# Four mixers, one image per core: residual, leaky convolution and attention output of the third stage summed in PSUM by TensorE

## The chip, the cores and the metric

The program runs on one Trainium2 chip with eight NeuronCores. Each core works on one image of the batch of eight, with no exchange between the cores. The metric is the device time in microseconds of the slowest core in one execution; lower is better.

## What is computed

x has shape 8 x 96 x 32 x 32. Four residual stages follow one another, each on a group-normalised x (`_gn`: 32 groups of 3 channels). The first two are attentions with 8 heads over 1024 pixels, the last a depthwise convolution. The change lies in the third, the mixing stage, and in the first steps of the fourth:

```python
h = r * (x_fwd + x_bwd) * 0.5                 # two scans over the pixels
mu = jnp.mean(h, -1, keepdims=True)
var = jnp.mean((h - mu) ** 2, -1, keepdims=True)
hn = (h - mu) * jax.lax.rsqrt(var + 1e-05) * ln_g + ln_b
out_g = jnp.einsum('btc,dc->btd', hn, Wo)
...
y = jnp.where(y > 0, y, 0.01 * y)             # y: 3x3 convolution of x with a batch norm
return out_g * gamma_g + y * gamma_s
...
x = x + _L2_conv_ref(_gn(x), ...)
x = x + _L3_conv_ref(_gn(x), ...)
```

gamma_g and gamma_s are one gain per channel.

## The kernel before

An image lies in SBUF as 96 channels (partitions) x 1024 pixels. PSUM banks hold 512 fp32 values, so most work comes in two halves of 512 pixels (`HALVES`). The program has two blocks with a barrier between them: the first holds both attentions, the second `rwkv` (the mixing stage) and `depthwise`. Every engine has a list of instructions in the order in which the code was written, and semaphores tie the lists together; there is no scheduler.

**The mixing stage.** VectorE runs the two scan directions: `scan(peak, ...)` (L1129), `f1` (L1142), scans of `bb` and `aa`, products, and at the end, by halves, `h` (L1208). TensorE makes the products with the weights (L974), subtracts and adds by identity matmuls (L980, L1006), and puts the nine taps of the convolution into the PSUM region `ps_conv` (L998). ScalarE takes the convolution out with its batch norm (`take_conv`, L1075) and adds a per-channel constant to x (L1098, semaphore `x_shifted`).

**Its end**, on which all turns. For each half of h, TensorE multiplies 128 pixels at a time of h with `turn_mix` (L1038): the identity beside the centred output weights with ln_g in them. That gives, pixels on the partitions, h itself (for the variance) and the mixed output, in `ps_turned`. VectorE takes statistics (`bn_stats` L1214, `bn_aggr` L1217). Behind the first half it makes the leaky ReLU of the whole convolution (L1221), behind the second x + gamma_s * leaky (L1226, `x_mixed`). ScalarE takes the square root (L1117); VectorE inverts it and improves it by a Newton step (L1229 to L1233), scales the mixed output (`normed`, L1237). TensorE transposes that back to channels on the partitions (L1046, into `ps_out`), and VectorE adds it to x with gamma_g (L1243, `x_final`).

**The norm of the next stage** (`Norm`) waits for `x_final`: `bn_stats` of each half of x (L76), `bn_aggr` (L78), one more instruction (L79, `chan_done`), and then a matmul on TensorE that averages over groups (L103), which VectorE waits for (L83).

**Filler.** `keep_clock` (L144) issues bf16 matmuls on a tile of zeros whose results nobody reads. There are ten (`WARM_TURN`) between L1038 and L1046, ten behind L1046, and four more in front of L103 (`WARM_NORM[3]` is (4, 8)). They stand in TensorE's list like any instruction, so what follows waits for them:

```python
            keep_clock(pe, warm, ps_turned[0][:, 0, :], WARM_TURN)
...
    def tensor(self, pe, group, unused, group_avg_in=None):
        keep_clock(pe, self.warm, unused, self.warmth[0])
        ...
        pe.wait_ge(self.chan_done, self.turn + 1)
        pe.matmul(group, self.group_avg, self.moments[:], start=True, stop=True).then_inc(self.group_done, 1)
```

In the trace an fp32 matmul has two records; a bf16 matmul and a transpose have one each.

Of the kernel before, what the change touches and what calls it, by code (L numbers as in the profile page):

```python
# [18 lines left out]
P = 128  # L19
# [28 lines left out]
class Norm:  # L48
# [5 lines left out]
    def __init__(self, turn, scratch, x, mean, rstd, group_avg, eps, warm, warmth, sems):  # L54
# [847 lines left out]
WARM_TURN = 10  # L902
# [5 lines left out]
def rwkv(nc, tag, bufs, x, mean, rstd, norm, x_ready, weights, const, eps, warm, cols, set_states, states, sems, prefetch):  # L908


    with ExitStack() as ctx:
# [6 lines left out]
        def both(name, shape):  # L918
# [16 lines left out]
        normed = sb("normed", [P, CHUNKS, C])  # L935
        regions = [ps(f"region{i}") for i in range(4)]
# [31 lines left out]
        def tensor(pe):  # L968
# [18 lines left out]
            product(ps_v, weights["v"]).then_inc(S["v_done"], 1)  # L987
            product(ps_f2[0], weights["k"], stop=False)
# [25 lines left out]
            less(ps_f2[1], after(peak, 1)).then_inc(D["f2_arg"][1], 1)  # L1014
            product(ps_ahead, weights["k"], stop=False)
# [4 lines left out]
            pe.wait_ge(S["ln_g_in"], 1)  # L1020
# [20 lines left out]
            keep_clock(pe, warm, ps_out[:, 0, :], WARM_TURN)  # L1041

            for i in range(HALVES):
                pe.wait_ge(S["normed"], i + 1)
                for c in range(CHUNKS_HALF):
                    ins = pe.transpose(ps_out[0:C, i, c * P:(c + 1) * P], normed[:, i * CHUNKS_HALF + c, :], const["ident"])  # L1046
                ins.then_inc(S["back"], 1)
            keep_clock(pe, warm, ps_turned[0][:, 0, :], WARM_TURN)

        def scalar(act):  # L1050
# [66 lines left out]
            act.activation(std[:], moments[:, :, 1], ACT.Sqrt, bias=eps[:, 0:1]).then_inc(S["std_done"], 1)  # L1117

        def vector(dve):
# [16 lines left out]
            dve.tensor_scalar(turn_mix[:, C:], weights["o"], cols["ln_g"], None, ALU.mult).then_inc(S["ln_g_in"], 1)  # L1136
            dve.wait_ge(S["k_done"], 1)
            for d in range(DIRECTIONS):
# [4 lines left out]
                                         op0=ALU.add, op1=ALU.subtract).then_inc(D["f1_arg"][d], 1)  # L1143

# [39 lines left out]
            for i in range(HALVES):  # L1184
# [13 lines left out]
            done(dve.scalar_tensor_tensor(out=num[0][:], in0=num[0][:], scalar=-0.5, in1=whole(ps_den[1]), op0=ALU.mult,  # L1198
                                          op1=ALU.mult))
# [11 lines left out]
            for i in range(HALVES):  # L1211
# [34 lines left out]
        def gpsimd(pool):  # L1246
            set_states(pool)
# [554 lines left out]
```

## Time and profile before

| | |
|---|---|
| median of 3 runs | 392.77 us (392.04 to 394.51) |
| the profiled execution | 393.25 us |
| span of its slowest core, core 0 | 391.2 us |
| spans of the other cores | 385.3 to 388.9 us |
| TensorE busy | 349.3 us (89%) |
| VectorE busy | 303.2 us (77%) |
| ScalarE busy | 205.2 us (52%) |
| GpSimd busy | 46.9 us (12%) |

The span runs from a core's first to its last instruction; the execution's own time is 2.05 us more. Names in the rows: PE is TensorE, PEld its weight loads, DVE VectorE, ACT ScalarE, POOL GpSimd, `l_region` any of the stage's PSUM regions, `l_psum` a bank of the fourth stage, `x_sb` x, `l_e`, `l_f`, `l_num` tiles of the scans. The granted clock is the share of 2.4 GHz that TensorE was given: 1.00 is 2.4 GHz and 0.50 is 1.2 GHz. The second block begins at 304.8 us of core 0's span, the fourth stage at some 361 us.

### The profile page before, as it was taken

The numbers are of one execution on the slowest core, as the hardware profiler recorded it, in microseconds if no ns is written. First come the engines' busy times: TensorE is split into PE (matmuls) and PEld (weight loads), VectorE is DVE, ScalarE is ACT, GpSimd is POOL, SyncE is SP. The second block draws the span as 40 slices with busy tenths as digits, with TensorE's granted clock in tenths as the row PEclk, the third lists the DMA queues.
The fourth block names the chain that finished last, engine by engine and source line by source line (L and its number), as shares of the span: only waits on it lengthen the run. The fifth ranks groups of instructions, "written<-read, shape, count | busy, mean of one in ns | idle before, by whom it ended". The sixth has DMA issues, their size and how long they took to land. (4 is left out here: it accounts for less than half of the span.)

```text
span 391.2 us, 7130 instructions; the slowest of 8 cores (385.3 to 391.2 us)
## 1 busy us (share of the span) xinstructions
PE 349.3 (89%) x2881; PEld 161.4 (41%) x2887; DVE 303.2 (77%) x554; ACT 205.2 (52%) x251; POOL 46.9 (12%) x81
## 2 busy tenths in 40 slices
PE   7998999999989799998998999999896799979993
PEld 2455333333333253564554333333332333335683
DVE  4576999999970538787678999999912499998882
ACT  2362777876778224402444776777774369630311
POOL 7960000000000000175000000000000300000000
PEclk9999999999999699999999999999998699996998
DMA  7297000000010010000692000000000999910001
GB/s 187 51 240 169 3 0 3 3 1 3 4 34 15 0 42 3 0 0 3 157 230 46 1 3 3 1 3 2 3 3 2 102 123 124 122 14 0 2 3 42
DMA packets 42824, 17.04 MB, mean 44 GB/s; under 512 B 38344, under 2 KB 40040, under 8 KB 42792
## 3 DMA queue, kind: packets, MB, share of 16 engines
q1 hardware_dynamic: 42456, 16.32, 24.9%
q8 instruction: 22, 0.36, 0.4%
q10 hardware_dynamic: 336, 0.27, 0.3%
q14 instruction: 10, 0.08, 0.1%
HBM read 6.96 MB, written 0.68 MB: 20 GB/s over the span
## 5 line engine op out<-in xcount | busy, mean ns | idle before, releaser
L476 DVE TENSOR_REDUCE l_maxima<-l_banks 128x1 f32<-128x512 f32 x256 | 162.0, 679 | 13.6 <-PE l_banks L304 11.9
L451 ACT ACTIVATE l_probs<-l_scores 128x1024 f32<-128x1024 f32 x128 | 127.8, 1025 | 46.4 <-PE l_scores L328 46.4
L340 PE MATMUL l_banks<-l_probs,v_ext_sb 128*32 128x256 f32 x1024 | 81.4, 391 | 0.3 <-ACT l_weighed L445 0.3
L328 PE MATMUL l_scores<-q_swapped_sb,k_swapped_sb 64*128 64x512 f32 x138 | 54.1, 454 | 4.3 <-DMA q_swapped_sb<-l_shift 2.9
L304 PE MATMUL l_banks<-k_stack_sb,q_stack_sb 64*128 64x512 f32 x128 | 50.4, 456 | 0.7 <-DVE k_stack_sb L470 0.7
L304 PE MATMUL l_banks<-k_swapped_sb,q_swapped_sb 64*128 64x512 f32 x128 | 49.8, 454 | 0.2
L328 PE MATMUL l_scores<-q_stack_sb,k_stack_sb 64*128 64x512 f32 x118 | 47.4, 459 | 2.5 <-ACT l_probs L451 2.5
L340 PEld LDWEIGHTS l_banks<-l_probs,v_ext_sb 128*32 128x32 f32 x1024 | 20.4, 108 | 41.7 <-ACT l_probs L451 23.9
L328 PEld LDWEIGHTS l_scores<-q_swapped_sb,k_swapped_sb 64*128 64x128 f32 x138 | 21.7, 184 | 30.6 <-issue 22.3
L563 POOL TENSOR_TENSOR two_heads_sb<-l_turned,l_inv 128x96 f32<-128x96 f32 x16 | 5.6, 349 | 215.0 <-DVE l_inv L509 215.0
L328 PEld LDWEIGHTS l_scores<-q_stack_sb,k_stack_sb 64*128 64x128 f32 x118 | 18.6, 184 | 30.2 <-issue 18.0
L504 DVE STREAM_TRANSPOSE l_turned<-l_weighed 128x256 f32<-128x256 f32 x16 | 7.0, 437 | 25.9 <-ACT l_weighed L445 25.9
L304 PEld LDWEIGHTS l_banks<-k_stack_sb,q_stack_sb 64*128 64x128 f32 x128 | 20.1, 184 | 6.9 <-issue 4.3
L304 PEld LDWEIGHTS l_banks<-k_swapped_sb,q_swapped_sb 64*128 64x128 f32 x128 | 20.3, 184 | 2.3 <-issue 1.3
L736 PE MATMUL samp_samples<-img_sb,samp_wx 128*128 128x288 f32 x64 | 17.3, 415 | 0.7 <-DVE samp_weighed L862 0.5
L879 POOL TENSOR_TENSOR samp_six<-samp_weighed 128x576 f32<-128x576 f32 x8 | 11.8, 1478 | 38.7 <-DVE samp_weighed L862 38.7
L998 PE MATMUL l_region<-l_xhat_sb,w_conv_sb 128*96 128x512 f32 x36 | 15.9, 592 | 0.0
L1320 PE MATMUL l_psum<-rows_t_sb,toeplitz_sb 128*32 128x32 f32 x576 | 14.5, 255 | 1.5 <-issue 1.1
L1320 PEld LDWEIGHTS l_psum<-rows_t_sb,toeplitz_sb 128*32 128x32 f32 x576 | 13.6, 134 | 2.7 <-issue 2.7
L862 DVE TENSOR_TENSOR samp_weighed<-samp_samples,samp_wy 128x576 f32<-128x576 f32 x16 | 11.8, 755 | 3.2 <-PE samp_samples L736 3.0
L736 PEld LDWEIGHTS samp_samples<-img_sb,samp_wx 128*128 128x128 f32 x64 | 11.5, 189 | 6.6 <-issue 2.5
L144 PE MATMUL l_region<-warm_sb 128*128 128x512 bf16 x30 | 11.0, 533 | 3.5 <-PEq L1401 3.3
(261 smaller groups left out, 448.5 us busy)
## 6 DMA issues: line engine op xcount, KB each, us to landing
toeplitz_sb<-taps_rows SPq DMA_DIRECT2D x4, 1152.0 KB, 21.0
q_swapped_sb<-q_stack_sb SPq DMA_DIRECT2D x16, 256.0 KB, 5.5
k_swapped_sb<-k_stack_sb SPq DMA_DIRECT2D x16, 256.0 KB, 5.9
w_conv_sb<-conv SPq DMA_DIRECT2D x1, 432.0 KB, 6.6
x_quads_sb<-xhat_sb SPq DMA_DIRECT2D x4, 96.0 KB
out<-x_sb SPq DMA_DIRECT2D x2, 192.0 KB, 2.1
w_sb<-w SPq DMA_DIRECT2D x2, 144.0 KB, 5.2
proj_sb<-proj SPq DMA_DIRECT2D x16, 18.0 KB
```

The costliest lines, as they stand in the source:

```text
L144: pe.matmul(bank, warm[:, 0:P], warm[:], start=True, stop=True)
L304: pe.matmul(ring[r % RING][:], rows(0, h)[:, c * P:(c + 1) * P], rows(1, h)[:, half(i)], start=True, stop=True).then_inc(S["ring_filled"], 1)
L328: ins = pe.matmul(scores[u % 2][:, i, :], rows(1, h)[:, c * P:(c + 1) * P], rows(0, h)[:, half(i)], start=True, stop=True)
L340: ins = pe.matmul(pv[32 * j:32 * j + 32, 0:QUARTER], v_ext[:, c, h, :], probs[:, u % PROBS, j * QUARTER:(j + 1) * QUARTER], start=(c == 0) ...
L451: act.activation(probs[:, u % PROBS, :], scores[u % 2][:].rearrange("p i n -> p (i n)"), ACT.Exp).then_inc(S["exp_done"], 1)
L476: ins = dve.tensor_reduce(maxima[:, h % 2, c, i:i + 1], ring[r % RING][:], AX.X, ALU.max)
L504: dve.transpose(turned[h % 2][:], weighed[h % 2][:]).then_inc(S["pv_turned"], 1)
L736: ins = pe.matmul(samples[two][:, g, 0:WINDOW * GROUP_DIM].rearrange("p (r c) -> p r c", c=GROUP_DIM), wx[:, t * P:(t + 1) * P], img[:, tw ...
L862: dve.tensor_tensor(weighed[t % 2][:, :, two * 2:two * 2 + 2].rearrange("p r g c -> p g r c"), samples[two][:, :, 0:WINDOW * GROUP_DIM].re ...
L879: pool.tensor_tensor(six[i][:], weighed[i][:, 0:WINDOW // 2], weighed[i][:, WINDOW // 2:], ALU.add).then_inc(S["six_done"], 1)
L998: ins = pe.matmul(ps_conv[0:C, i, :].rearrange("p (y x) -> p y x", x=W), weights["conv"][:, t, :], rows, start=(t == 0), stop=(t == 8), sk ...
L1320: ins = pe.matmul(batch(m)[32 * k:32 * k + 32, cc, :], toeplitz[:, 32 * k + c, s, :], rows_t[:, k, 4 * s:4 * s + H, c], start=(cc == 0 and ...
```

## The change

Four things are altered. TensorE now makes the new x as a sum in `ps_out`: x by an identity matmul, the leaky convolution by a diagonal matrix with gamma_s, and on top the scaled output. That last one was a transpose and is now an ordinary matmul against the identity, since it adds to what lies in PSUM. gamma_g moves into `turn_mix`: a matmul of ones with diag(gamma_g) lays gamma_g out along a row, and VectorE multiplies it in. VectorE no longer makes x + gamma_s * leaky, nor the last sum; its leaky ReLU comes in halves. The next norm's `bn_stats` reads `ps_out` as soon as a half is there, and ScalarE copies each half of `ps_out` to x behind that; the fourth stage's normalisation of x waits for both copies (`x_taken`). The filler between L1038 and L1046 goes from ten to two, with two more in front of L1038.

```diff
@@ class Norm
         self.chan_done, self.group_done, self.var_done, self.std_done, self.link, self.normed = tuple(sems)
+        self.halves = lambda h: x[:, half(h)]
+        self.half_seen = None
+
+    def read_from(self, halves, half_seen):
+
+        self.halves, self.half_seen = halves, half_seen
+
+    def seen(self, h):
+
+        return (self.half_seen, h + 1) if h < HALVES - 1 else (self.link, self.turn * self.LINKS + 1)
...
-            ins = dve.bn_stats(stats[:, h, :], x[:, half(h)])
+            ins = dve.bn_stats(stats[:, h, :], self.halves(h))
+            if h < HALVES - 1 and self.half_seen is not None:
+                ins.then_inc(self.half_seen, 1)
...
-WARM_TURN = 10
+WARM_TURN, WARM_H, WARM_MIXED = 10, 2, 2
...
@@ rwkv, tensor(pe)
             product(ps_v, weights["v"]).then_inc(S["v_done"], 1)
+            pe.wait_ge(S["gains_set"], 3)
+            pe.matmul(gamma_row, all_ones[:], gamma_g[:], start=True, stop=True).then_inc(S["gamma_row_done"], 1)
             product(ps_f2[0], weights["k"], stop=False)
...
+            pe.wait_ge(S["ln_g_in"], 1)
             product(ps_ahead, weights["k"], stop=False)
...
             convolve(EARLY_TAPS + 1, HALVES * 9)
+            pe.wait_ge(S["sums_read"], 1)
+            pe.wait_ge(S["x_shifted"], 1)
+            for i in range(HALVES):
+                pe.matmul(ps_out[0:C, i, :], const["ident"][0:C, 0:C], x[:, half(i)], start=True, stop=False, skip_group_check=True)
             pe.wait_ge(S["gate_done"], 1)
+            keep_clock(pe, warm, ps_turned[0][:, 0, :], WARM_H)
...
-            keep_clock(pe, warm, ps_out[:, 0, :], WARM_TURN)
+            for i in range(HALVES):
+                pe.wait_ge(S["leaky_done"], i + 1)
+                pe.matmul(ps_out[0:C, i, :], gamma_s[:], leaky[:, half(i)], start=False, stop=False, skip_group_check=True)
+            keep_clock(pe, warm, ps_conv[:, 0, :], WARM_MIXED)
 
             for i in range(HALVES):
                 pe.wait_ge(S["normed"], i + 1)
                 for c in range(CHUNKS_HALF):
-                    ins = pe.transpose(ps_out[0:C, i, c * P:(c + 1) * P], normed[:, i * CHUNKS_HALF + c, :], const["ident"])
+                    ins = pe.matmul(ps_out[0:C, i, c * P:(c + 1) * P], normed[:, i * CHUNKS_HALF + c, :], const["ident"],
+                                    start=False, stop=True, skip_group_check=True)
                 ins.then_inc(S["back"], 1)
             keep_clock(pe, warm, ps_turned[0][:, 0, :], WARM_TURN)
@@ rwkv, scalar(act)
             act.activation(std[:], moments[:, :, 1], ACT.Sqrt, bias=eps[:, 0:1]).then_inc(S["std_done"], 1)
+            for i in range(HALVES):
+                act.wait_ge(*next_norm.seen(i))
+                act.activation(x[:, half(i)], ps_out[0:C, i, :], ACT.Copy).then_inc(S["x_final"], 1)
@@ rwkv, vector(dve)
-            dve.tensor_scalar(turn_mix[:, C:], weights["o"], cols["ln_g"], None, ALU.mult).then_inc(S["ln_g_in"], 1)
...
+                if d == 0:
+                    dve.wait_ge(S["gamma_row_done"], 1)
+                    dve.scalar_tensor_tensor(out=turn_mix[:, C:], in0=weights["o"], scalar=cols["ln_g"], in1=gamma_row,
+                                             op0=ALU.mult, op1=ALU.mult).then_inc(S["ln_g_in"], 1)
...
-                if i == 0:
-                    dve.wait_ge(S["conv_out"], HALVES)
-                    dve.scalar_tensor_tensor(out=leaky[:], in0=conv[:], scalar=LEAK, in1=conv[:], op0=ALU.mult, op1=ALU.max
-                                             ).then_inc(S["leaky_done"], 1)
-                else:
-                    dve.wait_ge(S["leaky_done"], 1)
-                    dve.wait_ge(S["x_shifted"], 1)
-                    dve.scalar_tensor_tensor(out=x[:], in0=leaky[:], scalar=cols["gamma_s"], in1=x[:], op0=ALU.mult, op1=ALU.add
-                                             ).then_inc(S["x_mixed"], 1)
+                dve.wait_ge(S["conv_out"], i + 1)
+                dve.scalar_tensor_tensor(out=leaky[:, half(i)], in0=conv[:, half(i)], scalar=LEAK, in1=conv[:, half(i)],
+                                         op0=ALU.mult, op1=ALU.max).then_inc(S["leaky_done"], 1)
...
-            dve.wait_ge(S["x_mixed"], 1)
-            for i in range(HALVES):
-                dve.wait_ge(S["back"], i + 1)
-                dve.scalar_tensor_tensor(out=x[:, half(i)], in0=ps_out[0:C, i, :], scalar=cols["gamma_g"], in1=x[:, half(i)],
-                                         op0=ALU.mult, op1=ALU.add).then_inc(S["x_final"], 1)
@@ rwkv, gpsimd(pool)
             set_states(pool)
+            pool.memset(all_ones[:], 1.0).then_inc(S["gains_set"], 1)
+            for gain, name in ((gamma_g, "gamma_g"), (gamma_s, "gamma_s")):
+                pool.tensor_tensor(gain[:], const["ident"][0:C, 0:C], cols[name].broadcast_to([C, C]), ALU.mult
+                                   ).then_inc(S["gains_set"], 1)
@@ rwkv, its end
+        next_norm.read_from(lambda h: ps_out[0:C, h, :], S["half_seen"])
         return {"tensor": tensor, "scalar": scalar, "vector": vector, "gpsimd": gpsimd, "sync": sync}, [
-            (S["x_final"], i + 1) for i in range(HALVES)], (S["h_done"], HALVES)
+            (S["back"], i + 1) for i in range(HALVES)], (S["x_final"], HALVES), (S["h_done"], HALVES)
@@ depthwise, vector(dve)
             norm.vector(dve, psum[-2][0:C, 0:2], x_ready)
             dve.wait_ge(*rows_zero)
+            dve.wait_ge(*x_taken)
```

**TensorE, end of the mixing stage, before:**

```order
L998 MATMUL l_region<-l_xhat_sb,w_conv_sb 96x512 x15
L1038 MATMUL l_region<-l_turn_mix,l_h 128x192 x8
L144 MATMUL l_region<-warm_sb 128x512 x10
L1046 MATMUL l_region<-consts_sb,l_normed 96x128 x8
L144 MATMUL l_region<-warm_sb 128x512 x10
L144 MATMUL l_psum<-warm_sb 128x512 x4
L103 MATMUL l_psum<-gn_moments_sb,consts_sb 96x2
```

**TensorE, the same place, now** (names as above; `l_leaky` with `l_gamma_s` is the diagonal matmul, `x_sb` with `consts_sb` the identity matmul of x):

```order
L1014 MATMUL l_region<-l_xhat_sb,w_conv_sb 96x512 x15
L1053 MATMUL l_region<-x_sb,consts_sb 96x512 x2
L156 MATMUL l_region<-warm_sb 128x512 x2
L1059 MATMUL l_region<-l_turn_mix,l_h 128x192 x8
L1064 MATMUL l_region<-l_leaky,l_gamma_s 96x512 x2
L156 MATMUL l_region<-warm_sb 128x512 x2
L1070 MATMUL l_region<-consts_sb,l_normed 96x128 x8
L156 MATMUL l_region<-warm_sb 128x512 x10
L156 MATMUL l_psum<-warm_sb 128x512 x4
L115 MATMUL l_psum<-gn_moments_sb,consts_sb 96x2
```

Two identity matmuls and two fillers stand where there was nothing between the convolution and the turning of h; two diagonal matmuls and two fillers stand where ten fillers were. Behind the matmuls of `l_normed` nothing moved: fourteen fillers, then the group matmul.

**VectorE, from the leaky ReLU to the fourth stage's norm, before** (`l_moments` are mean and variance of 128 pixels each, `gn_stats_sb` the statistics of the next norm):

```order
L1221 SCALAR_TENSOR_TENSOR l_leaky<-l_conv 96x1024
L1214 BN_STATS l_stats<-l_region 128x6 x4
L1217 BN_AGGR l_moments<-l_stats 128x2 x4
L1226 SCALAR_TENSOR_TENSOR x_sb<-l_leaky,vectors_sb,x_sb 96x1024
L1229 RECIPROCAL l_scale<-l_std 128x8
L1230 TENSOR_SCALAR l_var<-l_moments,eps_sb 128x8
L1231 TENSOR_TENSOR l_square<-l_scale 128x8
L1232 TENSOR_TENSOR l_square<-l_square,l_var 128x8
L1233 SCALAR_TENSOR_TENSOR l_scale<-l_square,l_scale 128x8
L1237 TENSOR_TENSOR l_normed<-l_region,l_scale 128x384 x2
L1243 SCALAR_TENSOR_TENSOR x_sb<-l_region,vectors_sb,x_sb 96x512 x2
L76 BN_STATS gn_stats_sb<-x_sb 96x6 x2
```

**VectorE, the same place, now:**

```order
L1252 SCALAR_TENSOR_TENSOR l_leaky<-l_conv 96x512
L1246 BN_STATS l_stats<-l_region 128x6 x4
L1249 BN_AGGR l_moments<-l_stats 128x2 x4
L1252 SCALAR_TENSOR_TENSOR l_leaky<-l_conv 96x512
L1255 RECIPROCAL l_scale<-l_std 128x8
L1256 TENSOR_SCALAR l_var<-l_moments,eps_sb 128x8
L1257 TENSOR_TENSOR l_square<-l_scale 128x8
L1258 TENSOR_TENSOR l_square<-l_square,l_var 128x8
L1259 SCALAR_TENSOR_TENSOR l_scale<-l_square,l_scale 128x8
L1263 TENSOR_TENSOR l_normed<-l_region,l_scale 128x384 x2
L86 BN_STATS gn_stats_sb<-l_region 96x6 x2
L90 BN_AGGR gn_moments_sb<-gn_stats_sb 96x2
```

The 1024-wide L1221 and L1226 became two of 512 (L1252), the pair at L1243 is gone, and the next norm's statistics follow the scaling at once and read `l_region`.

**VectorE, start of the mixing stage, before:**

```order
L1133 TENSOR_SCALAR l_xhat_sb<-x_sb,mean_sb,rstd_sb 96x32x32
L1135 COPY l_turn_mix<-consts_sb 96x96
L1136 TENSOR_SCALAR l_turn_mix<-w_sb,vectors_sb 96x96
L1129 SCALAR_TENSOR_TENSOR l_peak_sb<-vectors_sb,l_region 96x1024
L1142 SCALAR_TENSOR_TENSOR l_f<-l_peak_sb,vectors_sb 96x1024
L1129 SCALAR_TENSOR_TENSOR l_peak_sb<-vectors_sb,l_region 96x1024
L1142 SCALAR_TENSOR_TENSOR l_f<-l_peak_sb,vectors_sb 96x1024
```

**VectorE, the same place, now:**

```order
L1161 TENSOR_SCALAR l_xhat_sb<-x_sb,mean_sb,rstd_sb 96x32x32
L1163 COPY l_turn_mix<-consts_sb 96x96
L1157 SCALAR_TENSOR_TENSOR l_peak_sb<-vectors_sb,l_region 96x1024
L1169 SCALAR_TENSOR_TENSOR l_f<-l_peak_sb,vectors_sb 96x1024
L1173 SCALAR_TENSOR_TENSOR l_turn_mix<-w_sb,vectors_sb,l_region 96x96
L1157 SCALAR_TENSOR_TENSOR l_peak_sb<-vectors_sb,l_region 96x1024
L1169 SCALAR_TENSOR_TENSOR l_f<-l_peak_sb,vectors_sb 96x1024
```

The 96x96 instruction that makes the second half of `l_turn_mix` moved from ahead of the first scan of `l_peak_sb` to between the first `l_f` and the second scan, and reads PSUM.

## Rows read from the trace of the kernel before

**Rows 1.** The slowest of the eight cores, its span and mean granted clock.

```profile
core 0: 391.2 us, clock 0.967
```

**Rows 2.** Chain of waits in order of time, core 0: start us, us, what.

```profile
352.12 2.92 PE l_region L1038 x8
...
355.27 3.64 PE l_region L144 x9
...
358.92 1.10 PE l_region L1046 x8
360.02 2.16 PE l_region L144 x10
362.18 0.86 PE l_psum L144 x4
```

**Rows 3.** Windows, core 0: us, busy PE, PEld, DVE, ACT, POOL; PEclk, DMA, GB/s.

```profile
348.00:350.00 2.00, 0.21 (x1) 0.00 (x0) 1.93 (x4) 0.78 (x1) 0.00 (x0) 1.00 0.00 0
350.00:352.10 2.10, 1.69 (x8) 1.27 (x8) 2.07 (x5) 0.00 (x0) 0.00 (x0) 0.87 0.04 12
352.10:355.10 3.00, 2.92 (x8) 2.70 (x10) 2.18 (x10) 0.00 (x0) 0.76 (x4) 0.50 0.00 0
355.10:358.30 3.20, 3.03 (x8) 1.10 (x8) 3.03 (x14) 0.30 (x1) 0.00 (x0) 0.50 0.00 0
358.30:363.10 4.80, 4.79 (x28) 2.52 (x27) 4.04 (x8) 0.00 (x0) 0.00 (x0) 0.99 0.00 0
312.40:352.10 39.70, 36.73 (x92) 14.30 (x90) 39.13 (x33) 25.19 (x30) 0.00 (x0) 0.99 0.99 96
```

**Rows 4.** Timeline of TensorE, core 0: start us, us, engine, line, operation.

```profile
335.17 13.04 PE L998 MATMUL l_region<-l_xhat_sb,w_conv_sb 128*96 128x512 f32 x30
350.29 4.76 PE L1038 MATMUL l_region<-l_turn_mix,l_h 96*128 96x192 f32 x16 [2.08 <-DVE l_h L1208]
...
362.88 0.27 PE L103 MATMUL l_psum<-gn_moments_sb,consts_sb 96*96 96x2 f32 x2
```

**Rows 5.** Timeline of VectorE and, last row, ScalarE, core 0, end of the mixing stage.

```profile
351.38 0.69 DVE L1208 SCALAR_TENSOR_TENSOR l_h<-l_newton,l_num 96x512 f32<-96x512 f32 x1
...
353.11 1.19 DVE L1221 SCALAR_TENSOR_TENSOR l_leaky<-l_conv 96x1024 f32<-96x1024 f32 x1
355.09 0.76 DVE L1214 BATCH_NORM_STATS2 l_stats<-l_region 128x6 f32<-128x96 f32 x4 [0.79 <-PE l_region L1038]
355.88 0.38 DVE L1217 BATCH_NORM_AGGREGATE l_moments<-l_stats 128x2 f32<-128x6 f32 x4
356.17 1.25 DVE L1226 SCALAR_TENSOR_TENSOR x_sb<-l_leaky,vectors_sb,x_sb 96x1024 f32<-96x1024 f32 x1
357.34 0.19 DVE L1229 RECIPROCAL l_scale<-l_std 128x8 f32<-128x8 f32 x1
...
358.30 1.02 DVE L1237 TENSOR_TENSOR l_normed<-l_region,l_scale 128x384 f32<-128x384 f32 x2
359.67 1.41 DVE L1243 SCALAR_TENSOR_TENSOR x_sb<-l_region,vectors_sb,x_sb 96x512 f32<-96x512 f32 x2 [0.35 <-PE l_region L1046]
361.00 1.27 DVE L76 BATCH_NORM_STATS2 gn_stats_sb<-x_sb 96x6 f32<-96x512 f32 x2
...
362.55 0.21 DVE L79 SCALAR_TENSOR_TENSOR gn_moments_sb<-gn_moments_sb 96x1 f32<-96x1 f32 x1
...
356.36 0.30 ACT L1117 ACTIVATE l_std<-l_moments,eps_sb 128x8 f32<-128x8 f32 x1 [7.33 <-DVE l_moments L1217]
```

**Rows 6.** Lines L1046 and L396: duration ns, first and last start us, forms.

```profile
L1046 PE MATMUL l_region<-consts_sb,l_normed x8: 272/273/312, 358.9 to 359.7; 128*96 128x128 f32 x8
...
L396 PE MATMUL l_scores<-w_sb,xhat_sb x16: 275/275/350, 28.5 to 30.3; 128*128 128x96 f32 x16
```

**Rows 7.** Timeline of VectorE, core 0, start of the mixing stage.

```profile
309.45 0.26 DVE L1136 TENSOR_SCALAR l_turn_mix<-w_sb,vectors_sb 96x96 f32<-96x96 f32 x1
312.42 2.28 DVE L1129 TENSOR_TENSOR_SCAN l_peak_sb<-vectors_sb,l_region 96x1024 f32<-96x1024 f32 x1 [2.71 <-PE l_region L974]
```

More of the change, by code:

```diff
@@ L905, with rwkv @@
 DIRECTIONS = 2
-def rwkv(nc, tag, bufs, x, mean, rstd, norm, x_ready, weights, const, eps, warm, cols, set_states, states, sems, prefetch):
+def rwkv(nc, tag, bufs, x, mean, rstd, norm, next_norm, x_ready, weights, const, eps, warm, cols, set_states, states, sems, prefetch):
     with ExitStack() as ctx:
@@ L935, in rwkv @@
         normed = sb("normed", [P, CHUNKS, C])
+        gamma_s, gamma_g, all_ones = (sb(n, [C, C]) for n in ("gamma_s", "gamma_g", "all_ones"))
         regions = [ps(f"region{i}") for i in range(4)]
@@ L940, in rwkv @@
         ps_den = [regions[2], regions[0]]
+        gamma_row = ps_ahead[0:C, 0, 0:C]
         names = ("xhat_ready", "k_done", "ku_out", "v_done", "r_done", "v_out", "gate_done", "gate_kept", "small_done", "ln_g_in",
                  "turn_mix_done", "shift_done", "x_shifted", "conv_done", "conv_out", "leaky_done", "common_done", "log_done",
-                 "inverse_done", "h_done", "x_mixed", "turned", "var_done", "std_done", "normed", "back", "dve_link",
-                 "table_loaded", "x_final")
+                 "inverse_done", "h_done", "sums_read", "turned", "var_done", "std_done", "normed", "back", "dve_link",
+                 "table_loaded", "x_final", "half_seen", "gains_set", "gamma_row_done")
         S = {n: sems(f"{tag}_{n}") for n in names}
@@ L1019, in tensor @@
             pe.wait_ge(D["f2_done"][1], 1)
-            pe.wait_ge(S["ln_g_in"], 1)
             pe.matmul(ps_small[0:C, 0, 0:C], const["chan_centre"], turn_mix[:, C:], start=True, stop=True)
@@ L1197, in vector @@
             dve.wait_ge(D["num_done"][0], 1)
-            done(dve.scalar_tensor_tensor(out=num[0][:], in0=num[0][:], scalar=-0.5, in1=whole(ps_den[1]), op0=ALU.mult,
-                                          op1=ALU.mult))
+            dve.scalar_tensor_tensor(out=num[0][:], in0=num[0][:], scalar=-0.5, in1=whole(ps_den[1]), op0=ALU.mult,
+                                     op1=ALU.mult).then_inc(S["sums_read"], 1)
+            dve.wait_ge(S["sums_read"], 1)
             dve.wait_ge(D["num_link"][1], 2)
@@ L1268, with depthwise @@
 TURNED_DVE = (0,)
-def depthwise(nc, tag, xhat, rows_t, x, mean, rstd, norm, x_ready, set_rows, rows_zero, ident, warm, toeplitz, toeplitz_in, last_taps, shift_t, out, stored, sems):
+def depthwise(nc, tag, xhat, rows_t, x, mean, rstd, norm, x_ready, x_taken, set_rows, rows_zero, ident, warm, toeplitz, toeplitz_in, last_taps, shift_t, out, stored, sems):
     with ExitStack() as ctx:
@@ L1696, in program @@
         weights = {n: w2[0:C, k] if n == "o" else w2[:, k] for k, n in enumerate(W2)}
-        mixing, x_ready, h_ready = rwkv(
-            nc, "l2", mix, x, mean, rstd, norm("l2", 2, 0), None, {**weights, "conv": w2_conv}, const, eps,
+        mixing_norm, last_norm = norm("l2", 2, 0), norm("l3", 3, 1)
+        mixing, x_ready, x_taken, h_ready = rwkv(
+            nc, "l2", mix, x, mean, rstd, mixing_norm, last_norm, None, {**weights, "conv": w2_conv}, const, eps,
             warm, cols, set_states, (states_set, 2 + DIRECTIONS), sems, load_toeplitz)
@@ L1710, in set_rows @@
             pool.memset(rows_t[:, :, REACH // 2 + DW_ROWS:, :], 0.0).then_inc(rows_zero, 1)
-        last = depthwise(nc, "l3", rows, rows_t, x, mean, rstd, norm("l3", 3, 1), x_ready, set_rows, (rows_zero, 1),
+        last = depthwise(nc, "l3", rows, rows_t, x, mean, rstd, last_norm, x_ready, x_taken, set_rows, (rows_zero, 1),
                          const["ident"], warm, toeplitz, toeplitz_in, last_taps, shift[:, 0:1], out, stored, sems)
```

## The prediction, made before the changed kernel ran

> **What bounds the kernel now.** I first read which core ends last: core 0 with 391.2 us [rows 1]. The execution took 393.25 us, 2.05 us around the span, and is 0.48 us above the median of 392.77. Then I read where the change lies and what sets the time there. VectorE is busy 39.13 of the 39.70 us from the first scan to the last piece of h [rows 3], so in that stretch whatever VectorE gets in addition is paid. Behind h the chain of waits changes to TensorE and stays there [rows 2]: the second half of h is turned in 2.92 us, then come fillers until 358.92 us, the transposes (1.10 us), and 2.16 + 0.86 us of fillers. The group matmul follows at 362.88 us [rows 4].
>
> The windows tell why turning is slow. TensorE had 1.00 until it ran out of work behind the convolution; it then waited 2.08 us for h [rows 4]. Within the first half's turning the grant falls: eight records take 1.69 us at 0.87, the next eight 2.92 us at 0.50, and 0.50 stays until about 358.3 us [rows 3]. That is 1.2 GHz instead of 2.4 GHz. VectorE runs nearly beside this chain: at 355.09 us its second statistics begin as the turning ends, and they lead through x + gamma_s * leaky (1.25 us), the small steps from 357.34 and the scaling at 358.30 us to the transposes [rows 5]. Shortening one of the two alone would gain nothing, as the fillers end at 358.92 us too. So I follow both.
>
> **The change, part by part, on core 0.**
>
> *Start of the stage.* The 96x96 instruction of `turn_mix` took 0.26 us in a wait of 2.71 us for the product of k, so removing it gives nothing [rows 7]. Its successor stands between two scans, where nothing hides it. Nearest rows: that 0.26 us, and 0.19 us for one of four statistics of 96 elements from PSUM (0.76 / 4) [rows 5]. Ends: 0.1 (pipelined) and 0.3 us, or nothing if a later wait took it up; but only 0.57 us of the long stretch are not busy. I take **+0.20**. It waits for the row of gamma_g; that matmul stands behind the product of v, which ScalarE takes before the first `f1` is done, and GpSimd's three small instructions have the 2.71 us wait as cover. TensorE's two short records delay what is behind them by some 0.2 us, which its waits for scans take up. All else shifts with VectorE.
>
> *Ahead of h.* TensorE's convolution of 30 records takes 13.04 us, 0.43 each, and ends at 348.2 us [rows 4]. Two identity matmuls are four such records, 1.72 us, and two fillers 2 x 0.216 = 0.43 us (2.16 / 10 [rows 2]). They end at some 350.4 us, where h is due at 350.29 + 0.20. Their waits are over by then: x was shifted far ahead, and the last reader of `ps_out` is a VectorE product six instructions before the end of h. If they ran 0.2 us over, the first half would be turned that much later, and VectorE needs it only at 352.0. So they cost nothing and fill the 2.08 us gap, and I expect 1.00 to stay.
>
> *Turning the second half.* At 1.00 eight records take at most the first half's 1.69 us, at the low level 2.92. From 352.12 it ends by 353.6 to 353.8. VectorE in the meantime makes half of the leaky ReLU: from 353.11, 0.69 us by the nearest 96x512 row (L1208), to 353.80 [rows 5]. The second statistics thus start at 353.75 instead of 355.09: **-1.34** (ends -1.2 and -1.45).
>
> *Behind the second statistics.* 1.25 us of x + gamma_s * leaky become 0.69 us for half a leaky ReLU: **-0.56**. The square root doesn't take its place: it ended at 356.66, 1.57 us behind the start of the statistics, while the leaky half ends at 355.88 - 355.09 + 0.29 + 0.69 = 1.77 us behind it [rows 5]. The small steps and the scaling keep their length, so the way back could begin at 358.92 - 1.34 - 0.56 = 357.02 us. TensorE by then has more to do: the first diagonal pair after 353.80 (0.86 us), the second after 353.75 + 1.77 = 355.52, to 356.4, two fillers to 356.8. That leaves 0.2 us.
>
> *The way back.* A transpose is one record each, 0.11 us apart (8 from 358.9 to 359.7 us); an fp32 matmul of similar shape has two, also 0.11 us apart (16 from 28.5 to 30.3 us, L396) [rows 6]. 16 records instead of 8: **+0.88**. Ends: 0, if pairs hide in one another, and +1.7 at 0.16 us a record, as in eight records in 1.3 to 1.7 us of the turning [rows 3]. I take the nearest, L396.
> A rule speaks against this step. The Trainium skill, "TensorE: Matmul & The Clock Gate", section "Terms", says that transpose mode makes fp32 four times faster; by it the plain matmuls would take four times the transposes' time, not twice. That is a rival below.
>
> *The tail.* VectorE's last sum (1.41 us for both halves) goes, and statistics are taken straight from PSUM. From the second of them to the end of L79 it was some 1.2 us (361.6 to 362.76), so VectorE is ready some 1.4 us after the way back [rows 5]. But fourteen fillers stand between it and the group matmul, 2.16 + 0.86 = 3.02 us, as before [rows 2, 4]. They were level with VectorE before (362.88 against 362.76) and now end 1.6 us later than it: **0**, and the gain of the removed sum is given away. ScalarE's two copies of x, and the new wait of the fourth stage for them, lie beside the fillers: two activations below 0.8 us each, due well ahead of the root that ScalarE does next; only normalising x is queued behind that wait.
>
> Sum: +0.20 - 1.34 - 0.56 + 0.88 = **-0.82 us**. From the execution's own 393.25 that is 392.4; against the median, 392.77 - 0.82 = 391.95, rounded **392.0 us**. With all ends taken the likeliest case reaches from 390.9 to 393.0. A measurement here tells about 1% from no change: 388.8 and 396.7 us.
>
> **Rivals.**
>
> 1. *The clock falls later, over the way back and the fillers (slower).* TensorE's work now comes in pieces: gaps of 0.5 us before the second half of h, 0.2 to 0.5 before the first diagonal pair, 0.8 before the second. If the grant went to 0.50 there and stayed for the 6 us for which it stayed low in rows 3, 1.76 us of the way back and 3.02 of fillers would double (+4.8), and the second diagonal pair and its fillers would be 0.7 late: 392.0 + 5.5 = 397.5 us. It makes the kernel slower by over 1% only if all fourteen fillers are in it. For it: one gap of 2.08 us was enough before. Against it: no gap is half as long now.
> 2. *The clock falls where it fell.* Then turning ends at 355.09 again, and TensorE's four diagonal records at the low level take 3.4 us, to 358.6, and the fillers 0.85, to 359.4: 0.5 late instead of 1.9 early, with +0.88 and +0.20: 392.77 + 1.6 = 394.4 us. For it: the wait between the two halves remains. Against: the wait ahead, after which it fell, is filled.
> 3. *Transposes are four times as fast.* 8 x 4 x 0.11 = 3.5 instead of 1.76 us: 392.0 + 1.76 = 393.7 us. The Trainium skill's rule on transposes, cited above, is of this kind. For it: nothing in the trace shows these operands in both forms. Against: 0.11 us per record and two records in L396.
> 4. *The fillers behind the way back don't decide.* If they were drained by the time the statistics are ready, the chain would go through VectorE, 1.6 us earlier: 390.4 us. For it: before, VectorE was only 0.12 us short of deciding. Against: their number and place are the same, and they start later than before relative to VectorE's work.
>
> **How the numbers follow.** The forecast has 0.75, rival 1 0.04, rival 2 0.07, rival 3 0.08, rival 4 0.06. The range goes from rival 4's 390.4 to 394.0, which holds the forecast with its ends, rival 3 and the runs' own scatter (392.04 to 394.51) and leaves out rival 1 and most of rival 2. Faster by over 1% needs 4 us, which no case gives: 0.03 for what I don't see. Slower by over 1%: rival 1 and a little, 0.05. Within 1%: 0.92.
>
> **What would show each step.** In the profile after: the grant at 1.00 from the convolution to the group matmul (or 0.50, rivals 1 and 2); the turning as sixteen records at 0.16 us; some 0.2 us between the first `f1` and the second scan; half leaky ReLUs of 0.69 us with the second statistics right behind the first; sixteen records of the way back over 1.8 us (3.5: rival 3); the group matmul 3.02 us behind it with VectorE's L91 done 1.6 us earlier (rival 4: right behind L91). From the last piece of h to the group matmul it was 362.88 - 352.07 = 10.8 us; I expect 9.8. Wrong I would be if the way back started later than 5.2 us behind h, or if a gap opened on VectorE between the scans.

## The result, and the profile after

Over 20 runs each, the changed kernel took 391.84 us (median) and the kernel before 393.75 us. The ratio of the changed kernel to the one before is 0.9961, with a 95% interval of 0.9943 to 0.9980; it leaves out one execution of each kernel, 407.58 and 415.34 us, that fell in a slower state of the chip. That is 1.5 us less, or 0.8 to 2.2 us. The forecast was 392.0 us and 0.82 us less.

The profile after is of another execution, in which core 0's second block began some 4 us earlier than in [rows 2]. So I compare intervals within a core. I read core 0 again; it isn't the slowest this time (core 5 is, 388.4 us), but between its scans and the group matmul all eight cores agree to 0.02 us. Timeline of TensorE, core 0, kernel after; it answers to [rows 2] and [rows 4]:

```profile
344.13 1.88 PE L1053 MATMUL l_region<-x_sb,consts_sb 96*96 96x512 f32 x4
345.85 0.60 PE L156 MATMUL l_region<-warm_sb 128*128 128x512 bf16 x2
346.28 1.56 PE L1059 MATMUL l_region<-l_turn_mix,l_h 96*128 96x192 f32 x8
348.20 1.57 PE L1059 MATMUL l_region<-l_turn_mix,l_h 96*128 96x192 f32 x8 [0.36 <-DVE l_h L1240]
349.86 1.10 PE L1064 MATMUL l_region<-l_leaky,l_gamma_s 96*96 96x512 f32 x2
351.61 1.10 PE L1064 MATMUL l_region<-l_leaky,l_gamma_s 96*96 96x512 f32 x2 [0.65 <-DVE l_leaky L1252]
352.54 0.60 PE L156 MATMUL l_region<-warm_sb 128*128 128x512 bf16 x2
353.05 1.99 PE L1070 MATMUL l_region<-consts_sb,l_normed 128*96 128x128 f32 x16
354.87 2.32 PE L156 MATMUL l_region<-warm_sb 128*128 128x512 bf16 x10
357.03 1.03 PE L156 MATMUL l_psum<-warm_sb 128*128 128x512 bf16 x4
357.89 0.25 PE L115 MATMUL l_psum<-gn_moments_sb,consts_sb 96*96 96x2 f32 x2
```

The 2.08 us wait ahead of h is filled, and both halves are turned in 1.56 us, where the second took 2.92 us. The way back now has sixteen records. Behind it stand the fourteen fillers as before. The windows of core 0 after (us, busy PE, PEld, DVE, ACT, POOL; PEclk, DMA, GB/s) answer to [rows 3]: the grant is 1.00 where it was 0.50.

```profile
346.20:348.20 2.00, 1.65 (x10) 1.27 (x8) 1.97 (x5) 0.00 (x0) 0.00 (x0) 1.00 0.02 4
348.20:349.80 1.60, 1.57 (x8) 1.27 (x8) 1.56 (x9) 0.00 (x0) 0.77 (x4) 1.00 0.00 0
349.80:353.05 3.25, 2.54 (x7) 0.69 (x7) 3.07 (x17) 0.30 (x1) 0.00 (x0) 1.00 0.00 0
```

Timeline of VectorE, core 0 after, from the last piece of h; it answers to [rows 5]:

```profile
347.46 0.69 DVE L1240 SCALAR_TENSOR_TENSOR l_h<-l_newton,l_num 96x512 f32<-96x512 f32 x1
...
349.15 0.65 DVE L1252 SCALAR_TENSOR_TENSOR l_leaky<-l_conv 96x512 f32<-96x512 f32 x1
349.81 0.76 DVE L1246 BATCH_NORM_STATS2 l_stats<-l_region 128x6 f32<-128x96 f32 x4
...
355.07 0.69 DVE L86 BATCH_NORM_STATS2 gn_stats_sb<-l_region 96x6 f32<-96x512 f32 x1 [0.18 <-PE l_region L1070]
355.80 0.20 DVE L90 BATCH_NORM_AGGREGATE gn_moments_sb<-gn_stats_sb 96x2 f32<-96x12 f32 x1
356.04 0.21 DVE L91 SCALAR_TENSOR_TENSOR gn_moments_sb<-gn_moments_sb 96x1 f32<-96x1 f32 x1
358.18 0.15 DVE L95 COPY mean_sb<-l_psum 96x1 f32<-96x1 f32 x1 [1.93 <-PE l_psum L115]
```

h ends at 348.15. VectorE has its statistics at 356.25 (356.04 + 0.21) and then waits 1.93 us for a matmul that starts at 357.89. In the old form VectorE was done at 362.76 and the matmul started at 362.88.

The 96x96 instruction stands alone between the first `f1` and the second scan, which begins 3.75 us after the first where it was 3.52 us before (315.94 against 312.42). Timeline of VectorE, core 0 after:

```profile
308.28 2.28 DVE L1157 TENSOR_TENSOR_SCAN l_peak_sb<-vectors_sb,l_region 96x1024 f32<-96x1024 f32 x1 [2.36 <-PE l_region L988]
...
311.80 0.30 DVE L1173 SCALAR_TENSOR_TENSOR l_turn_mix<-w_sb,vectors_sb,l_region 96x96 f32<-96x96 f32 x1
312.03 2.28 DVE L1157 TENSOR_TENSOR_SCAN l_peak_sb<-vectors_sb,l_region 96x1024 f32<-96x1024 f32 x1
```

Counted from the end of h, core 0, in us:

| | before | after |
|---|---|---|
| second statistics begin | 3.02 | 1.66 |
| way back begins | 6.85 | 4.90 |
| last record of the way back begins | 7.68 | 6.61 |
| VectorE ready (end of L79, L91) | 10.69 | 8.10 |
| group matmul begins | 10.81 | 9.74 |
| ahead of it: first scan to the end of h | 39.65 | 39.87 |

From the first scan to the group matmul core 0 thus became (39.65 + 10.81) - (39.87 + 9.74) = 50.46 - 49.61 = 0.85 us shorter.

### The profile page after: what moved, and what is told of

Same layout as the page of the kernel before. It is cut to its first block and busy times, and to the rows that moved or that the text cites. A ratio compares the mean times of both kernels' runs of the same rounds, so it can differ in the third digit from the quotient of the medians.

```text
span 388.4 us, 7160 instructions; the slowest of 8 cores (385.7 to 388.4 us)
## 1 busy us (share of the span) xinstructions
PE 349.2 (90%) x2899; PEld 161.1 (41%) x2899; DVE 300.7 (77%) x552; ACT 206.4 (53%) x253; POOL 47.2 (12%) x84
## 5 line engine op out<-in xcount | busy, mean ns | idle before, releaser
L1366 DVE SCALAR_TENSOR_TENSOR x_sb<-l_xhat_sb,last_taps_sb,x_sb 96x676 f32<-96x676 f32 (+6 forms) x13 | 12.9, 994 | 0.4
```

Of the source, the lines that this page charges most:

```text
L1366: dve.scalar_tensor_tensor(out=to, in0=xhat[:, 3 + REACH:3 + H, max(0, dx):W - max(0, -dx)], scalar=last_taps[:, REACH + dx:REACH + dx + 1 ...
```

## The experiments

"Way back" and "group matmul" are counted from the end of h throughout.

**The two kernels measured once more.** No edit.

> The changed kernel once more, beside the others on one chip. Theory: on every core the group matmul starts 9.74 us behind the last piece of h (before: 10.7 to 11.5 us), +0.22 us from the 96x96 instruction between the scans; so 0.9 to 1.5 us less than before, ratio 0.996 to 0.998. Rival (the measured 0.4% was partly chance of the draws): ratio 0.998 or above, with the same intervals in the trace.

The ratio was 0.9965 (0.9946 to 0.9984), and the group matmul came at 9.74 or 9.75 us on all eight cores, with 39.86 or 39.87 us ahead of h. The time is as the theory says, so the 0.4% of the first measurement came again.

**Fewer fillers behind the way back.**

```diff
-WARM_TURN, WARM_H, WARM_MIXED = 10, 2, 2
+WARM_TURN, WARM_H, WARM_MIXED = 2, 2, 2
```

> The changed kernel with WARM_TURN 2 instead of 10, so 6 fillers instead of 14 (1.30 instead of 3.02 us) between the way back and the group matmul. Theory (the fillers decide, statistics are ready 1.63 us before the group matmul): group matmul at 8.2 us behind the last piece of h instead of 9.74, right behind L91; total 1.5 us below the changed kernel, ratio to before 0.992. Rival (the fillers hold the clock): the granted clock falls to 0.50 in the fourth stage's start, the transposes of its rows take longer, and the gain is under 0.5 us or a loss.

The ratio was 0.9915 (0.9887 to 0.9943), from six runs of this kernel; medians 390.02 against 393.46 us. Timeline of TensorE and, last row, VectorE, core 0 of this kernel, whose h ends at 350.48:

```profile
357.19 0.59 PE L156 MATMUL l_region<-warm_sb 128*128 128x512 bf16 x2
357.62 1.02 PE L156 MATMUL l_psum<-warm_sb 128*128 128x512 bf16 x4
358.63 0.33 PE L115 MATMUL l_psum<-gn_moments_sb,consts_sb 96*96 96x2 f32 x2
```

```profile
358.36 0.21 DVE L91 SCALAR_TENSOR_TENSOR gn_moments_sb<-gn_moments_sb 96x1 f32<-96x1 f32 x1
```

The matmul starts 0.06 us after L91 has ended, 8.16 us behind h instead of 9.74, and the grant stays at 1.00 until the end of the last stage's matmuls. The eight fillers were 1.58 us of plain waiting. By the traces this kernel is 0.85 + 1.58 = 2.43 us shorter than the one before, a ratio of 0.994, which the interval holds. Rival 4 of the prediction described a kernel that only this edit makes.

**The clock alone, first try.** The kernel before, with TensorE's wait ahead of h filled.

```diff
 WARM_TURN = 10
+WARM_H = 9
...
             pe.wait_ge(S["gate_done"], 1)
+            keep_clock(pe, warm, ps_turned[0][:, 0, :], WARM_H)
```

> The kernel before with nine fillers (1.94 us) ahead of the turning of h and nothing else changed. Theory (the clock was half of what the change gained): granted clock 1.00 throughout, second turning ends 1.6 instead of 2.98 us behind h, VectorE then decides (its whole leaky ReLU ends 2.2 us behind h), second statistics at 2.15 instead of 3.02 us, group matmul at 9.9 instead of 10.8 us; ratio 0.997 to 0.998. Rival (the gain came from the sums that left VectorE): group matmul still at 10.7 us or later, ratio 1.000.

The ratio was 1.0002 (0.9979 to 1.0025): no gain, and neither of the two theories above had the reason. On four cores the group matmul did come at 9.89 us. On the other four it came at 11.54 to 11.57 us. Windows of core 2, one of these (us, busy PE, PEld, DVE, ACT, POOL; PEclk, DMA, GB/s), and its timeline of TensorE:

```profile
350.00:353.00 3.00, 2.64 (x16) 2.04 (x15) 2.93 (x11) 0.00 (x0) 0.76 (x4) 1.00 0.01 3
353.00:356.80 3.80, 1.86 (x9) 0.66 (x7) 3.63 (x16) 0.30 (x1) 0.00 (x0) 1.00 0.00 0
356.80:360.80 4.00, 3.79 (x14) 2.15 (x15) 3.46 (x7) 0.00 (x0) 0.00 (x0) 0.57 0.00 0
```

```profile
352.54 2.32 PE L144 MATMUL l_region<-warm_sb 128*128 128x512 bf16 x10
357.01 1.61 PE L1048 MATMUL l_region<-consts_sb,l_normed 128*96 128x128 f32 x8 [2.15 <-DVE l_normed L1239]
358.41 3.51 PE L144 MATMUL l_region<-warm_sb 128*128 128x512 bf16 x10
```

At full clock the ten fillers end 2.15 us ahead of the way back, and on these four cores the grant fell behind this new wait, over the transposes and the fillers that follow: ten fillers took 3.51 instead of 2.32 us. On the other four the wait was the same 2.15 us, and the grant stayed at 1.00. Filling one wait had opened another.

**The clock alone, second try.** Nineteen fillers instead of ten behind the turning, so that both waits are filled.

```diff
-WARM_H = 9
+WARM_H, WARM_MIXED = 9, 19
...
-            keep_clock(pe, warm, ps_out[:, 0, :], WARM_TURN)
+            keep_clock(pe, warm, ps_out[:, 0, :], WARM_MIXED)
```

> The kernel before with nine fillers ahead of the turning of h and nineteen (4.1 us) instead of ten behind it, so that both waits of TensorE are filled. Nine alone moved the fall of the clock to the wait behind the ten. Theory: granted clock 1.00 on all cores, group matmul 9.9 us behind the last piece of h on all eight, 0.9 to 1.6 us less than before, ratio 0.996 to 0.998, as good as the changed kernel (9.74 + 0.22). Then the sums in PSUM bought nothing but the filling of TensorE. Rival (the sums count for themselves): 10.3 us or more, or a ratio 0.001 or more above that of the changed kernel's.

The ratio was 0.9958 (0.9940 to 0.9977), and the group matmul came at 9.88 or 9.89 us on all eight cores. Timeline of TensorE, core 2 of this kernel:

```profile
351.44 4.27 PE L144 MATMUL l_region<-warm_sb 128*128 128x512 bf16 x19
355.90 1.10 PE L1048 MATMUL l_region<-consts_sb,l_normed 128*96 128x128 f32 x8 [0.20 <-DVE l_normed L1239]
```

The old way of computing with filled waits is as fast as the changed kernel: 39.64 + 9.89 = 49.53 us from the first scan to the group matmul, against 49.61. As it stands, the change gains no more than the full clock gives to the old form: what the sums in PSUM save is taken up by the longer way back, the 96x96 instruction and the unchanged fillers.

**The old form with fewer fillers behind the transposes**: the last kernel with 6 instead of 14 there.

```diff
-WARM_TURN = 10
+WARM_TURN = 2
```

> The kernel before with both waits of TensorE filled (as clock_both) and 6 fillers instead of 14 behind the transposes. Theory (in the old form VectorE's last sum over both halves ends just as fourteen fillers do, so fewer give nothing): group matmul at 9.8 us behind the last piece of h against 9.89, while the changed kernel with 6 fillers has 8.16; the sums in PSUM are then worth 1.6 us less the 0.22 at the start, but only with fewer fillers. Rival: group matmul at 9.0 us or earlier.

The group matmul came at 9.82 to 9.84 us on all cores. Timeline of TensorE, core 0:

```profile
358.17 0.33 PE L103 MATMUL l_psum<-gn_moments_sb,consts_sb 96*96 96x2 f32 x2 [1.49 <-DVE gn_moments_sb L79]
```

TensorE now waits 1.49 us for VectorE, and nothing is gained. With 6 fillers the new form has 8.16 us. So the sums in PSUM are worth 9.83 - 8.16 = 1.67 us, less the 0.22 us at the stage's start (39.87 against 39.65): 1.45 us, which appear only once the fillers are cut. Two experiments below bear on this number: with the row of gamma_g earlier the 0.22 us are saved, and GpSimd's products cost up to 0.28 us ahead of the first scan, which this sum leaves out.

**Without the four new fillers.**

```diff
-WARM_TURN, WARM_H, WARM_MIXED = 10, 2, 2
+WARM_TURN, WARM_H, WARM_MIXED = 10, 0, 0
```

> The changed kernel without the two fillers ahead of the turning and the two ahead of the way back; the fourteen behind it stay. Theory (the identity and diagonal matmuls alone are work enough): granted clock 1.00 on all cores, way back 4.90 us and group matmul 9.74 us behind the last piece of h, as with them. Rival (the four fillers hold the clock): 0.50 on at least one core, its group matmul at 11 us or later.

The grant was 1.00 and the group matmul came at 9.74 or 9.75 us on all cores. In this execution the four fillers do nothing; TensorE keeps 1.00 with the identity and diagonal matmuls alone.

**The identity matmuls behind the turning** instead of ahead of it, and without the two fillers there; the wait ahead of h is empty again.

```diff
-WARM_TURN, WARM_H, WARM_MIXED = 10, 2, 2
+WARM_TURN, WARM_H, WARM_MIXED = 10, 0, 2
...
-            for i in range(HALVES):
-                pe.matmul(ps_out[0:C, i, :], const["ident"][0:C, 0:C], x[:, half(i)], start=True, stop=False, skip_group_check=True)
...
                 ins.then_inc(S["turned"], 1)
+            for i in range(HALVES):
+                pe.matmul(ps_out[0:C, i, :], const["ident"][0:C, 0:C], x[:, half(i)], start=True, stop=False, skip_group_check=True)
```

> The changed kernel with the identity matmuls of x behind the turning of h instead of ahead of it, and without the two fillers there, so that TensorE's wait ahead of h is empty again. Theory (the clock falls after that wait, whatever follows): 0.50 within the turning on all cores; the second turning ends 2.7 to 3.7 us behind the last piece of h; identity and diagonal matmuls partly at 1.2 GHz; way back at 6.8 to 9 us instead of 4.90, group matmul at 11.5 to 13.5 us instead of 9.74, later than in the kernel before (10.8); ratio 1.002 to 1.008. Rival (the place of the identity matmuls doesn't matter): group matmul under 10.3 us.

The ratio was 1.0048 (1.0020 to 1.0075). The group matmul came at 11.2 us (three cores) and 12.9 to 13.2 us (four). On core 4 the turning stayed at full speed and it came at 10.09 us, so "on all cores" was wrong. Windows of core 2 (columns as above):

```profile
350.70:352.70 2.00, 1.83 (x8) 1.41 (x8) 1.92 (x4) 0.00 (x0) 0.00 (x0) 0.81 0.05 12
352.70:355.70 3.00, 3.00 (x10) 2.96 (x10) 1.74 (x10) 0.00 (x0) 0.77 (x4) 0.50 0.00 0
355.70:359.00 3.30, 3.30 (x5) 1.02 (x5) 3.13 (x16) 0.30 (x1) 0.00 (x0) 0.54 0.00 0
```

The same arithmetic, placed behind the wait instead of in it, turns a gain into a loss. Core 4 tells the two causes apart: at 1.00 the new place of the matmuls costs 10.09 - 9.74 = 0.35 us, and what the other seven cores lose beyond that, 1.1 to 3.1 us, they lose with the clock.

**Transposes for the way back.** They overwrite the sums, so x and the leaky convolution are left out of the stage's output.

```diff
-                    ins = pe.matmul(ps_out[0:C, i, c * P:(c + 1) * P], normed[:, i * CHUNKS_HALF + c, :], const["ident"],
-                                    start=False, stop=True, skip_group_check=True)
+                    ins = pe.transpose(ps_out[0:C, i, c * P:(c + 1) * P], normed[:, i * CHUNKS_HALF + c, :], const["ident"])
```

> The changed kernel with transposes (one record each) for the way back, which overwrite the sums: x and the leaky convolution are left out of the mixing stage's output. All other work stays. Theory (a plain fp32 matmul costs two records of 0.107 us, a transpose one of 0.107 to 0.11): the way back takes 0.85 us less, the group matmul comes at 8.9 us instead of 9.74. Rival (VectorE or the second half's scaling decides when it ends): less than 0.5 us.

The group matmul came at 8.86 or 8.87 us instead of 9.74: 0.88 us. Timeline of TensorE, core 0:

```profile
357.05 1.11 PE L1070 MATMUL l_region<-consts_sb,l_normed 128*96 128x128 f32 x8
```

Eight transposes against eight fp32 matmuls of the same operands: 1.11 against 1.99 us, with starts 0.84 against 1.71 us from first to last. By the Trainium skill ("TensorE: Matmul & The Clock Gate", section "Terms") transposes would be four times as fast in fp32; here the factor is about two (1.71 against 0.84 us), and the measurement decides.

**The row of gamma_g ahead of the product of k.**

```diff
             norm.tensor(pe, regions[3][0:C, 0, 0:2], regions[3][:, 1, :])
+            pe.wait_ge(S["gains_set"], 3)
+            pe.matmul(gamma_row, all_ones[:], gamma_g[:], start=True, stop=True).then_inc(S["gamma_row_done"], 1)
             pe.wait_ge(S["xhat_ready"], 1)
...
             product(ps_v, weights["v"]).then_inc(S["v_done"], 1)
-            pe.wait_ge(S["gains_set"], 3)
-            pe.matmul(gamma_row, all_ones[:], gamma_g[:], start=True, stop=True).then_inc(S["gamma_row_done"], 1)
```

with the 96x96 instruction behind the copy of the identity, ahead of the first scan.

> The changed kernel with the matmul of gamma_g's row ahead of the product of k and VectorE's 96x96 instruction back in its wait for k. Theory: from the first scan to the last piece of h 39.65 us as before instead of 39.87, and TensorE's two short records cost under 0.2 us ahead of the product of k, nothing where VectorE's normalised x comes later than the fillers; total 0.0 to 0.2 us below the changed kernel. Rival: TensorE waits for GpSimd's three instructions ahead of the product of k, so the first scan starts later by 0.5 us or more and the kernel is slower than the changed one.

39.64 us from the first scan to h on all cores. The ratio was 0.9957 (0.9930 to 0.9985), which can't be told from the changed kernel's. From the end of L91 (the last step of the stage's norm ahead of its group matmul) to the first scan, the least of the eight cores is 5.13 us, against 5.18 and 5.12 in the two profiles of the changed kernel, so TensorE's two records cost nothing that can be seen.

That number led to something else. In the two profiles of the kernel before, the least is 4.84 and 4.88 us. From the same point to the end of the normalised x it is 2.78 us on every core of the kernel before and 3.06 on every core of the changed one. Timeline of VectorE and of GpSimd, core 6 of the changed kernel:

```profile
306.31 0.39 DVE L104 SCALAR_TENSOR_TENSOR gn_square_sb<-rstd_sb,gn_minus_half_sb 96x1 f32<-96x1 f32 x1
306.73 0.27 DVE L106 SCALAR_TENSOR_TENSOR rstd_sb<-gn_square_sb,rstd_sb 96x1 f32<-96x1 f32 x1
```

```profile
306.33 0.35 POOL L1271 TENSOR_TENSOR l_gamma_g<-consts_sb,vectors_sb 96x96 f32<-96x96 f32 x1
306.63 0.35 POOL L1271 TENSOR_TENSOR l_gamma_s<-consts_sb,vectors_sb 96x96 f32<-96x96 f32 x1
```

On core 7 of the kernel before, the two steps of VectorE without GpSimd beside them:

```profile
306.38 0.21 DVE L92 SCALAR_TENSOR_TENSOR gn_square_sb<-rstd_sb,gn_minus_half_sb 96x1 f32<-96x1 f32 x1
306.63 0.15 DVE L94 SCALAR_TENSOR_TENSOR rstd_sb<-gn_square_sb,rstd_sb 96x1 f32<-96x1 f32 x1
```

**GpSimd's three instructions later**, on top of fewer fillers.

```diff
             set_states(pool)
+            pool.wait_ge(S["xhat_ready"], 1)
             pool.memset(all_ones[:], 1.0).then_inc(S["gains_set"], 1)
```

> The changed kernel with 6 fillers instead of 14 behind the way back (as turn2), and GpSimd waits for the normalised x before it makes ones and the two diagonal matrices. In the changed kernel these three stand beside VectorE's last two steps of the norm, which take 0.39 and 0.27 us there instead of 0.22 and 0.16. Theory (the two engines slow each other): with GpSimd later, from the end of L91 to the end of the normalised x 2.78 us as before instead of 3.06, on all cores; cores whose fillers end early start their first scan 0.28 us earlier (4.84 to 4.9 us behind L91 at the least, instead of 5.12); group matmul at 8.16 us as turn2; the row of gamma_g is still there when VectorE asks for it, 39.87 us from first scan to h. Total 0 to 0.3 us below turn2. Rival (something else stretches the two): 3.06 us as now.

2.78 us on all eight cores again, 39.87 us from the first scan to h, group matmul at 8.16 or 8.17 us. Timeline of VectorE, core 6 of this kernel, the two steps alone again:

```profile
306.04 0.22 DVE L104 SCALAR_TENSOR_TENSOR gn_square_sb<-rstd_sb,gn_minus_half_sb 96x1 f32<-96x1 f32 x1
306.29 0.16 DVE L106 SCALAR_TENSOR_TENSOR rstd_sb<-gn_square_sb,rstd_sb 96x1 f32<-96x1 f32 x1
```

So GpSimd's products did cost VectorE 0.28 us. The least from L91 to the first scan was 4.98 us, not the expected 4.84 to 4.9; in this execution TensorE's fillers ended behind the normalised x on all cores. The ratio was 0.9960 (0.9931 to 0.9989): in the total the 0.28 us isn't seen, and of the 1.58 us of fewer fillers little or nothing.

**Fewer fillers and the early row together.** Both edits from above.

> The changed kernel with 6 fillers instead of 14 behind the way back and the 96x96 instruction back in the wait for k: the two savings together. Theory: first scan to last h 39.64 us, group matmul at 8.16 us: 1.8 us below the changed kernel, 2.6 or more below the one before, ratio 0.990 to 0.9935. Rival (the earlier instruction costs as much ahead of the first scan): ratio as of turn2, 0.9915 or above, with the first scan later by 0.2 us behind k.

39.64 us to h and 8.16 us to the group matmul on all cores, as the theory has it; the ratio was 0.9950 (0.9929 to 0.9970), above the expected bracket and where the rival had put it. The rival's reason isn't in the traces: the least from L91 to the first scan is 5.15 us, against 5.12 with fewer fillers alone, and the kernel is shorter than that one by 0.22 us behind the first scan. Two such kernels can't be ranked by these measurements.

**The kernel before, a second profile.** No edit.

> The kernel before, profiled a second time, to see how its cores scatter between the last piece of h and the group matmul (10.7 to 11.5 us in the first profile, 9.74 on all cores of the changed kernel). Theory (part of the 1.5 us that was measured beyond the 0.85 us of a usual core is that the time goes by the slowest core, and the fall of the clock costs some cores more): at least one core of eight at 11.4 us or more again. Rival (scatter of other parts of the program): all cores at 10.7 to 10.9 us.

The group matmul came at 10.57 us on three cores and at 10.81 or 10.82 on five. So the theory failed, and the rival was near but not exact, as three cores lie below its 10.7 us. The 11.51 us of core 7 in the first profile is the only such value in sixteen.

## Why the prediction was right, and where it wasn't

The mechanism and the sign were right, and on core 0 the sum was met: 0.85 us where 0.82 was forecast.

- *Start of the stage*: +0.20 forecast, +0.22 measured (39.87 against 39.65 us), confirmed by moving the instruction away.
- *Ahead of h*: the identity matmuls and two fillers took up the wait at no cost, and the grant stayed at 1.00. The step was right; the fillers in it were not needed.
- *Turning and statistics*: second statistics 1.36 us earlier (-1.34 forecast), and the way back 1.95 us earlier (-1.90).
- *The way back*: +0.88 forecast from L396; the time from its first to its last record grew from 0.83 to 1.71 us. The closeness is partly luck: L396 in [rows 6] gives 1.8 / 15 = 0.12 us a record, where the prediction read 0.11; with 0.12 the term would have been some +1.0 and the sum some -0.7 (estimates from that row).
- *The tail*: the fillers decide. VectorE was forecast 1.6 us ahead of them and is 1.64 us ahead of the group matmul; it is 3.13 us from the last record of the way back to the group matmul both times.

The step that failed is the cover of GpSimd: "GpSimd's three small instructions have the 2.71 us wait as cover". They run earlier, beside VectorE's norm, and lengthen it by 0.28 us, a term that the sum doesn't have. On core 0 of [rows 7] that would have cost nothing, as TensorE's fillers ended last there, 1.0 us behind the normalised x; on a core whose fillers end earlier, the first scan waits for VectorE, and the 0.28 us are paid (least from L91 to the first scan 5.12 us in place of 4.84). I had looked at the order on each engine and not at what ran beside it on another.

The trace bears out none of the four rivals for the changed kernel. Rival 1 needed a wait of TensorE and came true in another kernel: nine fillers alone let the clock fall over the way back on four cores, for 1.65 us (9.89 to 11.54), not the 5.5 us I had priced; the grant rose again before most of the fourteen fillers had run. Rival 2's condition came back with the identity matmuls behind the turning. Its price of 1.6 us over the kernel before was near the 1.9 us measured (1.0048 of 392.56), which is partly luck, since on the seven cores whose clock fell the group matmul came 0.4 to 2.3 us later than in the kernel before (11.21 to 13.15 against 10.81 us). Rival 3 is refuted, and rival 4 is what the shortened filler makes.

The total of 0.4% is nearly twice the 0.22% that 0.85 us makes of 393 us. The interval ends at 0.2%, so the two don't contradict each other, and the kernel with filled waits, 0.93 us shorter by its trace, also measured 0.42%. What stays open is whether the rest is scatter. The later kernels point that way: fewer fillers measured more than its traces say (0.9915 against 0.994), and the two kernels that add to it measured less (0.9950 and 0.9960), all within their intervals. The start of the second block differs by some 5 us between the cores of one execution, and the time goes by the slowest. My guess that the fall of the clock costs some cores much more in each execution wasn't borne out by the second profile of the kernel before.

## What to carry to other kernels

Where an instruction-free wait lets the TensorE clock fall, useful work moved into that wait can bring the whole gain of a change that was made for another reason; test this by filling the wait with idle matmuls alone, and look for the next wait that opens behind it. Fillers are sized for the waits they stand in: when the other engine gets faster, count them again, or they keep what was won. Here the removed work was worth more than the clock (1.45 against 0.93 us), and none of it was seen until the fillers were cut. For work given to an engine that seems free, look at what runs beside it at that time, not only at what waits for it.

## What the runs showed of the hardware

- After an idle stretch of 2.07 or 2.08 us TensorE's grant fell from 1.00 to 0.50 on all cores in both profiles of the kernel before, but on seven of eight with the identity matmuls behind the turning, and after 2.15 us on four of eight in the kernel before with nine fillers ahead of the turning. The same wait in the same program is paid on one core and not on another.
- A GpSimd product of 96x96 fp32 beside a VectorE instruction on one column stretched the latter from 0.21 to 0.39 and from 0.15 to 0.27 us. Both VectorE instructions have two inputs in SBUF. The Trainium skill, "Advanced Engine Details and Errata" (section "GPSIMD Details"), says that the Pool engine shares a read and a write interface with VectorE and conflicts with instructions with two SBUF inputs; the trace agrees for these two.
